# Staging the convolution's windows through DRAM: 32 padded (channel, phase) rows and one load of 96 long rows

## What was changed

A tile of `x1` now goes to one of two DRAM buffers laid out as 32 rows, one for each (channel, phase), each row with 4 x 4 runs of 128 steps with a zero on either side (130). Four stores, one for each phase, write the runs. One load of 96 rows (3 shifts x 32 rows) of 2080 numbers each fills the window; the shift is one number in the start address in DRAM. So that the zeros are in DRAM, GpSimd clears 32 rows of both windows entirely, and SyncE copies them to the buffers. For this, `clear_windows` moves from behind the second `spread_values` to the front of that list, ahead of `spread_keys(0)`; its two waits, for the row sums of all weights, go with it.

```diff
+        win_rows = [nc.dram_tensor(f"x1_rows{n}", (TOKENS * win_w + 2,), F32, kind="Internal").ap() for n in range(2)]
...
+            def clear_pads():
+                sp.wait_ge(win_cleared, 2)
+                for n in range(2):
+                    sp.dma_start(win_rows[n][0:TOKENS * win_w].rearrange("(p w) -> p w", w=win_w),
+                                 x1_win[n][0:TOKENS].rearrange("p s g m -> p (s g m)")).then_inc(pads_cleared, 16)
+                    sp.dma_start(win_rows[n][TOKENS * win_w:].rearrange("(p w) -> p w", p=1),
+                                 x1_win[n][0:1, 0, 0, 0:2]).then_inc(pads_cleared, 16)
+                sp.wait_ge(pads_cleared, 64)
+
             def to_window(t):
-                rows = x1_dram[t * P:(t + 1) * P, :]
+                rows = win_rows[t % 2]
+                runs = rows[0:TOKENS * win_w].rearrange("(c ph sg m) -> ph sg c m", c=MEMBERS_IN, ph=PHASES, m=STEPS + 2)
                 sp.wait_ge(x1_ready, t + 1)
-                sp.dma_start(rows, x1[:, t, :]).then_inc(x1_stored, 16)
-                sp.wait_ge(x1_stored, 16 * (t + 1))
-                if t == 0:
-                    sp.wait_ge(win_cleared, 4)
+                reached(sp, windowed[t % 2], 16 * (t // 2))
+                for ph in range(PHASES):
+                    sp.dma_start(runs[ph, :, :, 1:1 + STEPS], x1[:, t, STEPS * ph:STEPS * (ph + 1)]).then_inc(x1_stored, 16)
+                sp.wait_ge(x1_stored, 16 * PHASES * (t + 1))
                 reached(sp, conv_done, t - 1)
-                for shift in range(3):
-                    sp.dma_start(x1_win[t % 2][TOKENS * shift:TOKENS * (shift + 1), :, :, 2 - shift:2 - shift + STEPS]
-                                 .rearrange("p s g m -> p (s g) m"),
-                                 rows.rearrange("(sg c) (ph m) -> (c ph) sg m", c=MEMBERS_IN, m=STEPS)
-                                 ).then_inc(windowed, 16)
+                sp.dma_start(x1_win[t % 2].rearrange("p s g m -> p (s g m)"),
+                             bass.AP(rows.tensor, rows.offset, [[1, 3], [win_w, TOKENS], [1, win_w]])).then_inc(windowed[t % 2], 16)
...
+            clear_pads()
             for t in range(TILES):
                 to_window(t)
...
                 for n in range(2):
-                    pool.memset(x1_win[n][0:TOKENS, :, :, 1:2], 0.0).then_inc(win_cleared, 1)
-                    pool.wait_ge(win_cleared, 2 * n + 1)
-                    pool.memset(x1_win[n][2 * TOKENS:WINDOW, :, :, STEPS:STEPS + 1], 0.0).then_inc(win_cleared, 1)
-                    pool.wait_ge(win_cleared, 2 * n + 2)
-
+                    pool.memset(x1_win[n][0:TOKENS, :, :, :], 0.0).then_inc(win_cleared, 1)
+
+            clear_windows()
             spread_keys(0)
             spread_keys(1)
...
             spread_values(1)
-            clear_windows()
             normalise(1, 0)
...
             def convolve(t):
-                pe.wait_ge(windowed, 16 * 3 * (t + 1))
+                pe.wait_ge(windowed[t % 2], 16 * (t // 2 + 1))
...
-                              x1_win[t % 2][:, :, g, 1:1 + STEPS], start=True, stop=True)
+                              x1_win[t % 2][:, :, g, 0:STEPS], start=True, stop=True)
```

More of the change, by code:

```diff
@@ L162, in build @@
         g_fin = guards[:, 2 * ROWS:3 * ROWS].bitcast(I32)
-        x1_dram = nc.dram_tensor("x1_turned", (ROWS, HIDDEN), F32, kind="Internal").ap()
+        win_rows = [nc.dram_tensor(f"x1_rows{n}", (TOKENS * win_w + 2,), F32, kind="Internal").ap() for n in range(2)]
         bank = [ctx.enter_context(nc.psum_tensor(f"bank{n}", [P, HIDDEN], F32)) for n in range(8)]
@@ L189, in build @@
         ones_ready, quad_ready, sums_cleared = sem("ones_ready"), sem("quad_ready"), sem("sums_cleared")
-        win_cleared, table_ready = sem("win_cleared"), sem("table_ready")
+        win_cleared, pads_cleared, table_ready = sem("win_cleared"), sem("pads_cleared"), sem("table_ready")
         cond_done, cond_gelu = sem("cond_done"), sem("cond_gelu")
@@ L222, in build @@
         x1_stored = sem("x1_stored")
-        windowed, conv_done, conv_biased = sem("windowed"), sem("conv_done"), sem("conv_biased")
+        windowed = [sem(f"windowed{n}") for n in range(2)]
+        conv_done, conv_biased = sem("conv_done"), sem("conv_biased")
         convT_done, convT_copied = sem("convT_done"), sem("convT_copied")
```

## The computation

```python
x = x + attention(conditional_mix(x, cond))      # this is x1
c = conv1d(x, weight, padding=4, groups=4) + ctx[:, :, None] + bias[None, :, None]
logits = c @ router_w.T + router_b               # 8 experts
w = top-2 gates from softmax(logits)
h = einsum('nd,erd->ner', c, A) * w[:, :, None]
x = x + einsum('ner,eor->no', h, Bm) * 0.5
```

## Baseline

| what | value |
|---|---|
| median of 3 runs (lowest to highest) | 139.6 us (139.51 to 140.67) |
| profiled execution: its own time, its span | 139.15 us, 137.3 us |
| TensorE busy, whole span | 117.1 us (85%) |
| TensorE busy from 34 to 106 us | 71.02 of 72 us |
| TensorE busy from 106 to 112 us, mean granted clock | 1.56 of 6 us, 0.77 |
| TensorE from 112 to 118 us, mean granted clock | 0.66 |
| share of DMA engines busy, 82 to 118 us | 0.69 to 0.87 |
| window loads: 24 of 256 KB, issue to landing | median 4.4 us |
| waits of TensorE's matmuls for a window load | 4.9 us, in 2 places |
| last convolution (tile 7) starts | 125.59 us |

### Profiler output for the unedited kernel

One profiled execution on the slowest core, in us unless ns is written; L12 is line 12 of the kernel. 1 busy time (PEld: TensorE's weight loads), 2 busy tenths in 40 slices (PEclk: granted clock), 3 DMA queues, 4 the chain that ended last, 5 costly groups with the idle time before them and its releaser, 6 DMA issues. The chain is left out here.

```text
span 137.3 us, 2543 instructions
## 1 busy us (share of the span) xinstructions
PE 117.1 (85%) x882; PEld 89.5 (65%) x882; DVE 94.5 (69%) x246; ACT 62.7 (46%) x138; POOL 48.6 (35%) x58
## 2 busy tenths in 40 slices
PE   0659999991999997999999999999999339998960
PEld 0447879981997987798987885866766005473720
DVE  0039369857995979999878949697276605676862
ACT  4378189944077566464775361635322000403320
POOL 1119000004115593786648955966330003000000
PEclk9999999999599999999999999999999955999998
DMA  3999999100000000000590196595967969498223
GB/s 69 376 386 425 391 423 395 49 2 2 0 5 0 0 0 0 5 2 0 159 148 3 76 174 138 123 185 125 185 143 162 172 133 208 124 209 302 81 90 139
DMA packets 18174, 19.27 MB, mean 140 GB/s; under 512 B 945, under 2 KB 13937, under 8 KB 17777
## 3 DMA queue, kind: packets, MB, share of 16 engines
q1 hardware_dynamic: 17744, 18.45, 49.4%
q10 hardware_dynamic: 416, 0.66, 1.3%
HBM read 14.91 MB, written 4.19 MB: 139 GB/s over the span
## 5 line engine op out<-in xcount | busy, mean ns | idle before, releaser
L1192 PE MATMUL bank<-mixed_hi,qkv_sign 128*128 128x256 f32 x96 | 24.3, 294 | 0.0
L355 POOL TENSOR_TENSOR probs<-probs,row_inv 128x512 f32<-128x512 f32 x16 | 17.1, 1068 | 20.4 <-DVE row_inv L856 20.3
L1193 PE MATMUL bank<-mixed_lo,qkv_sign 128*128 128x256 f32 x96 | 23.2, 284 | 0.0
L1192 PEld LDWEIGHTS bank<-mixed_hi,qkv_sign 128*128 128x128 f32 x96 | 18.8, 195 | 0.4 <-issue 0.4
L1193 PEld LDWEIGHTS bank<-mixed_lo,qkv_sign 128*128 128x128 f32 x96 | 18.8, 196 | 0.0
L361 POOL TENSOR_TENSOR x_all<-x_all,o_out 128x512 f32<-128x512 f32 x8 | 10.3, 1282 | 16.8 <-DVE o_out L870 16.8
L337 POOL TENSOR_TENSOR keys_diag<-kv,keymask 128x512 f32<-128x512 f32 x8 | 8.7, 1098 | 20.4 <-DVE calm L825 20.4
L500 ACT ACTIVATE probs<-probs 128x512 f32<-128x512 f32 x16 | 9.9, 628 | 8.6 <-DVE probs L846 8.4
L1285 PE MATMUL bank<-rows_sb,conv_w_sb 96*32 96x512 f32 x64 | 9.4, 662 | 4.9 <-DMA rows_sb<-x_turned 4.9
L1270 PE MATMUL bank<-wo_sign,attn_hi 128*128 128x512 f32 x32 | 13.3, 415 | 0.0
L1234 PE MATMUL bank<-keys_diag,queries 64*128 64x128 f32 x128 | 9.9, 297 | 3.7 <-issue 3.0
(11 more groups left out here) (139 smaller groups left out, 228.0 us busy)
## 6 DMA issues: line engine op xcount, KB each, us to landing
rows_sb<-x_turned SPq DMA_DIRECT2D x24, 256.0 KB, 4.4
x_turned<-x_all SPq DMA_DIRECT2D x8, 256.0 KB, 4.4
out_rows<-x_all SPq DMA_DIRECT2D x8, 256.0 KB, 3.1
qkvT_sb<-in_qkvT SPq DMA_DIRECT2D x4, 384.0 KB, 5.9
x_all<-in_x_rows SPq DMA_DIRECT2D x3, 512.0 KB, 11.3
rows_sb<-in_qkv_rows SPq DMA_DIRECT2D x1, 1536.0 KB, 10.5
rows_sb<-in_wo_rows SPq DMA_DIRECT2D x1, 1024.0 KB, 14.1
woT_sb<-in_woT SPq DMA_DIRECT2D x1, 1024.0 KB, 16.2
```

The costliest lines, as they stand in the source:

```text
L355: pool.tensor_tensor(probs[:, t % 2, h, :, :], probs[:, t % 2, h, :, :], row_inv[:, t % 2, h, :].unsqueeze(2).to_broadcast([P, HALF, TOKENS]),
L1192: mm(dst, w, mixed_hi[:, ph, cols(i % 2, PAIR)], start=(ph == 0 and n % 2 == 0), stop=False)
L1193: last = mm(dst, w, mixed_lo[:, ph, cols(i % 2, PAIR)], start=False, stop=(ph == PHASES - 1 and n % 2 == 1))
```

## Measured

New time over old: 1.774, so slower.

The kernel took 248.4 us in the median (245.6 to 254.9, 10 runs) against 140.1 us of the kernel before (138.5 to 141.7): 1.774 times as long, with an interval of 1.764 to 1.784. The profiled execution took 251.1 us. It lost some 4 us before 28 us, where its matmuls ran at half clock: the same pair took 1.91 us here and 1.02 us in the kernel before (the clock row of the page has a 9 there all the same). These 4 us are no part of what follows.

The account below looks back on a forecast made before the run. The windows' transfers were taken to bound the kernel at the end, with the clearing delaying its start: 139.6 - 6.4 + 5.0 = 138.2 us. Range 135.2 to 141.8 us.

Parts of the forecast that it names:

- The gain at the end: At the end, window transfers: a round falls from 6.3 us to about 5, convolution 5 follows 4 at once; 6.4 us off.
- Four stores in place of one: In the window rounds: 512 short pieces in four stores replace 128 longer ones, some 1.2 us more issuing.
- The loss at the start: At the start: clear_windows ahead of the first spread_keys delays keys and score matmuls, adding 5.0 us.
- The premise that nothing takes a delay at the start back: From 34 to 106 us TensorE is busy 71 of 72 us, so the 5.0 us delay stays.
- The way to the other side: Four odd-address stores cost as much as three loads; rounds above 6 us, 2 us back, 142.6 us; slower by over 1%: 0.22.
- the forecast's 1.8 us: At the start: each of two memsets of 2080 numbers per partition takes 1.8 us, estimated from the 128-number memset of 0.20 us.

## Looking back

### Why the prediction was wrong

The main cause. The kernel takes 248.4 us and not 140.1 because the window load runs on 3 of the 16 DMA engines. Its source is described as 3 shifts x 32 rows x 2080 numbers, with the 3 slowest. In the middle of such a load 0.19 of the DMA engines were busy and moved 56 GB/s; a load took some 17 us, and a round, from the load of one tile to that of the next, 18.5 to 20.2 us, where it had taken 6.4. With three loads of 32 rows in its place, the same 96 rows from the same addresses, the kernel took 153.6 us: 94.8 of the 108 us were this one dimension. With the two dimensions merely swapped, still one load, it took 155.3 us, and during a load 0.96 of the engines were busy and moved 231 GB/s (the window's rows then stand in another order than the convolution's weights expect; all sizes are the same). With the 3 kept slowest and the odd start addresses taken away, which leaves out the shifts, it took 253.8 us, with 0.19 of the engines busy in the load. So neither the odd addresses nor the length of the rows is at fault.

The Trainium skill says as much, in the page DMA: Bandwidth & Descriptors: by the section Why a DMA increments its semaphore by 16 and not by 1, a DMA gets the largest number of engines up to 16 that divides the slowest dimension of both its patterns, here 3 and 96, so 3; the rules for kernel authors advise to put "a dim whose size is a multiple of 16 (ideally the 128 partitions) outermost". The traces agree, with 0.19 and 0.96.

Point by point:

- The gain at the end: 96 long rows replace 1536 short pieces, so a round falls from 6.3 to about 5 us, a convolution no longer waits, and 6.4 us come off. This is the step that failed, twice over. I counted the pieces and did not read the pattern that deals them out: the round rose to 18.5 to 20.2 us. And with all engines at work the long rows are hardly faster. With three loads a round took 7.1 us on the mean, and TensorE waited 7.9 us for windows where it had waited 4.9. The DMA engines moved 231 GB/s during a load of 96 long rows and 216 GB/s during one of 1536 short pieces (stretches of one load each, of the kernel with the dimensions swapped and of the kernel before; stores that ran beside the load are in the GB/s):

```profile
106.10:110.20 4.10, 3.99 (x35) 3.19 (x33) 0.97 (x2) 1.50 (x4) 0.52 (x1) 1.00 0.96 231
```

```profile
79.53:83.84 4.31, 4.31 (x68) 3.00 (x64) 2.50 (x7) 2.72 (x5) 1.20 (x1) 1.00 1.12 216
```

  The loads take 4.10 and 4.31 us, over all eight tiles 3.4 to 5.6 and 4.0 to 5.5 us, so a sixteenth of the pieces did not make the load shorter. The engines were busy in both (1.12: pieces that overlap count twice). What kept them busy with the long rows is open: a row of 8320 bytes took 0.55 us on the mean in the first stretch, where a piece of 8192 bytes of the weights, loaded at the start of the same kernel, took 0.31 us (median).

- Four stores in place of one, taken as some 1.2 us more of issuing inside that gain. They take 2.45 us to issue in place of 0.33 to 0.49, and the load of a tile waits for all of them. Put alone into the kernel before, four stores made the rounds 7.1 us in place of 6.4, and the kernel 3.5 us slower (142.9 against 139.4 us). There was no gain to stand inside; they were a loss of their own.

- The loss at the start: clearing the windows ahead of the first keys delays them, and so the end, by 5.0 us. The sign was right, and so was the delay of the keys: with the dimensions swapped, they began at 38.01 us in place of 32.64, 5.4 us later. The price was mis-sized. With three loads, the kernel with the clearing in front took 153.6 us and that with the same clearing at its old place 146.5, so the place alone costs 7.0 us; and the full clearing at the old place costs the kernel before another 3.4 us (142.8 against 139.4), where I had counted none. Together 10.4 us for a term of 5.0. Part of the rest is the clock: TensorE waited 8.1 us for the keys where it had waited 3.0, and from 33 to 46 us the granted clock was 0.61 (kernel with the dimensions swapped) in place of 0.87 (kernel before), so that half clock, 1.2 of 2.4 GHz, lasted further into the projections that follow:

```profile
33.00:46.00 13.00, 6.86 (x43) 6.67 (x44) 6.64 (x14) 3.60 (x9) 5.59 (x4) 0.61 0.19 42
```

```profile
33.00:46.00 13.00, 12.22 (x99) 11.15 (x100) 11.30 (x23) 6.05 (x14) 5.12 (x5) 0.87 0.01 2
```

  In each row the number ahead of the last two is the clock. By the first store of x1 the 5.4 us had become 8.4 (72.91 us with the dimensions swapped, 64.56 before).

- The premise that nothing takes a delay at the start back, since TensorE is busy 71 of 72 us from 34 to 106 us. It held for the full clearing: 3.4 us more on GpSimd at 49 us came out whole at the end. It did not hold for the 4 us that the half clock before 28 us cost: the profiled execution with three loads lost them too, its keys began 3.8 us later than with the dimensions swapped (41.81 and 38.01 us), its first store of x1 2.5 us later (75.42 and 72.91), and its last window load at the same time (134.40 and 134.34). From 61 to 66 us the former had a granted clock of 1.00 and the latter 0.66; how much of it that explains is not shown, as the two also differ in their loads.

- The way to the other side: the four stores cost as much as the three loads did, and the kernel takes 142.6 us. The direction was right, and so was one of the culprits, at 3.5 us; but the load itself, which I never doubted, was the 95 us.

The account, in the order in which the change was undone: 94.8 us for the slowest dimension of the load, 7.0 for the place of the clearing, 6.9 for the rest, which two single runs split into 3.5 for the four stores and 3.4 for the full clearing. That these last two add up in the presence of the long rows is assumed, and stores into the padded rows, which take longer to issue than those into plain rows (2.45 us against 1.75 to 2.02 for four), were not run alone. Not settled: in two of the four profiled executions with the clearing in front, the matmuls from 18 to 27 us ran at half clock (one pair took 1.91 us in place of 1.02), before anything that the change moves had run, and in none of the other four; whether the change has a part in it the runs do not show.

### What to carry to other kernels

Read a transfer's pattern by its slowest dimension before its pieces are counted: a 3 in front put 780 KB on 3 engines, and swapping two dimensions, or three loads in place of one, gave the other 13 back. (The swap alone needs weights in the new order; three loads need nothing else.) In the profile this looked like a wait for DMA while the DMA row showed 1s and 2s; with loads on all engines 0.69 to 0.87 of them were busy in the same part of the kernel before. And fewer, longer pieces are no gain by themselves: here a load of 96 long rows took as long as one of 1536 pieces, while a longer chain of issues ahead of the load (3.5 us) and zeros laid down where TensorE waits (7.0 us) cost more than that brought.

### What the runs showed of the hardware

- With rows of 8320 bytes, 231 GB/s were moved over all engines (stores beside the load included) and 56 GB/s over three; odd start addresses made no difference that could be seen (0.19 of the engines and 57 GB/s without them).
- A load in 512-byte pieces was hardly slower than one in long rows: 4.31 us for 768 KB against 4.10 us for 780 KB.
- A memset on GpSimd of 2080 float32 in 32 partitions took 1.82 us, one of 16 in 32 partitions 0.12 us, one of 128 in 128 partitions 0.20 us. A line through the first two (0.82 ns for each number of a partition) gives 0.21 us for the third, so here the price went by the numbers per partition and not by the partitions. In proportion to the 0.20 us alone the long memset would have come to 3.3 us; the forecast's 1.8 us was near, but that row by itself does not give it.
- Issuing a store of 64 KB took 0.44 to 0.51 us into plain rows and mostly 0.61 to 0.65 us into the padded ones (1.75 to 2.02 and 2.45 to 2.61 us for four, once 3.09).
